# Index scores of twelve query tiles computed beside the first group's key selection, kept in memory, and loaded tile by tile in the first layer

## The chip, the cores and the metric

The kernel runs on one core of a Trainium2 chip. Its time is the device time of one launch in microseconds (us). Engines are named as the profile names them: PE is TensorE (matmuls), PEld its weight loads, DVE is VectorE, ACT is ScalarE, POOL is GpSimd, SP is SyncE, which here only issues DMAs (SPq is its queue).

## What is computed

One sequence of 2048 tokens of width 128 passes through two layers. The first is an attention in which each query attends to 64 keys picked by a cheap index score, and to the last 64 keys; the second is a plain attention and a mixture of experts. The part that the change touches is this:

```
q_idx = x @ wqi.T + bqi                       # [2048, 64]
k_idx = x[:, :A] @ wki.T + bki                # A = 1984 keys
idx_scores = relu(einsum('bse,bae->bsa', q_idx, k_idx))
_, top_idx = top_k(idx_scores, 64)            # 64 keys for each query
```

The kernel does not gather. It makes a mask from the 64 best scores and adds a large negative number to the scores of all other keys before the exponential.

## The kernel before

Queries are handled in four groups of 512, each of four tiles of 128 queries. For one tile of queries the index scores against all 2048 keys are four chunks of 512 columns: one f32 matmul each (`index_chunk`, L971; two instructions in the trace, so a chunk is two records). DVE copies a chunk from the PSUM to the tile `sw`, with relu and a small tie-breaker added (`copy_index_scores`, L1527), and takes the 8 best of each of 16 stripes (`scan_chunk`, L1541). After four chunks `take_top` finds the 64th best value (L1549 to L1551), writes the mask `Mq` (L1554) and signals `s_mq` (L1556). SP then transposes the mask by DMA into `MT` (`transpose_mask`, L490). `sw` exists once, so the next tile's scores can only be written after the mask.

The four tiles of the first group are selected ahead of the first layer's attention: there PE, ACT and POOL have next to nothing to do but those 16 chunks on PE. The tiles of group g + 1 are selected during the attention of group g. The attention of a group is 64 steps (`group`): four score matmuls (L1048), 16 small matmuls that add the mask (L1057), and the weighted values of two steps earlier (`weighted_values`, L1071). ACT takes two exponentials for each step (L766). The index chunks of tile i of the next group are issued behind steps 8, 19, 29 and 39 and the three steps after each (`TILE_STARTS`), into the bank `Mi`, and DVE's program has its scans at the same steps.

Every 16 steps PE has finished one quarter of the heads of the group and its accumulator `Po[:, 0]` must be copied away by DVE (`copy_outputs`, L1641) before the first weighted values of the next quarter. These copies stand in DVE's program at steps 17, 33 and 49, and the fourth at the start of the next group, where the tail of the previous group follows (normalise L1646, project L1096, residual L1660, statistics L1673, steps 2 to 7). DVE works strictly in the order of its program, which for one group is:

```
s = 8      four scans and take_top of tile 0
s = 17     copy_outputs, quarter 0
s = 19     four scans and take_top of tile 1
s = 29     four scans of tile 2
s = 33     copy_outputs, quarter 1, then take_top of tile 2
s = 39     four scans and take_top of tile 3
s = 49     copy_outputs, quarter 2
s = 51     compare_counts
```

Of the kernel before, what the change touches and what calls it, by code (L numbers as in the profile page):

```python
# [5 lines left out]
F32 = mybir.dt.float32  # L6
BF16 = mybir.dt.bfloat16
I32 = mybir.dt.int32
ALU = mybir.AluOpType
# [43 lines left out]

SLOT_TILES = TILES + E
GATHERS = 4
SHIFTS = 3 * TILES * H
SHIFT_STORES = 16 * (P // H)
HALVES = 2
# [51 lines left out]
def build(nc, in_, out):  # L110
    ctx = ExitStack()
    with ctx:
# [144 lines left out]
        X = SX[:, 4:6, :]  # L257
        Mi = Po[:, 1, :]

        def index_bank(t, c):  # L260

            return Sp[:, c, :] if t < TPG else Mi

        def working(keys):

            return keys.rearrange("p (b r i) -> p b r i", r=BLOCKS, i=KEY_BLOCK)[
# [4 lines left out]
        kd_ = [nc.dram_tensor(f"k_rows{a}", [D, SLOTS, S], BF16).ap() for a in range(2)]  # L271
        md = [nc.dram_tensor(f"shift_rows{a}", [H, 3, S], BF16).ap() for a in range(2)]

        token_rows = nc.dram_tensor("token_rows", [S, 2 * D], F32).ap()


        s_x = [sem(f"tokens_loaded{g}") for g in range(GROUPS)]
        s_w = sem("weights_loaded")
        s_moe_w = sem("expert_weights_loaded")
        s_const = sem("constants_ready")  # L280
# [53 lines left out]
        s_rc = sem("routing_constants_ready")  # L334
        s_g_ps = sem("gate_scores_ready")
        s_lg = sem("gate_scores_copied")
        s_rank_ps = sem("token_ranks_ready")
        s_place = sem("one_hot_and_sums_then_slot_rows_ready")
        s_rows = sem("token_rows_stored")
        s_w1s = sem("first_layer_copied")  # L340
        s_w2s = sem("second_layer_copied")
        s_xsT_ps = sem("slot_tile_transposed")
        s_xsT = sem("slot_tile_scaled")
        s_h_ps = sem("hidden_ready")
# [1 line left out]
        s_y_ps = sem("expert_output_ready")  # L346
        s_ys = sem("expert_output_copied")
        s_gat = [sem(f"slot_tile_gathered{i}") for i in range(GATHERS)]
        s_map = sem("slot_numbers_summed")
        s_index = sem("slot_sources_then_targets_ready")  # L350
        s_out = sem("results_scattered")
        s_chain = sem("vector_chain")
        s_enough = sem("masked_keys_compared")
# [34 lines left out]
        def _(sp):  # L388
# [70 lines left out]
            def load_q(G, hh, rows=True, shifts=True):  # L459
# [15 lines left out]
                if shifts:  # L475
# [5 lines left out]
                    for hx in range(2):  # L481
                        sp.dma_start(QA[64 * hx + KQ:64 * hx + KROWS, js, :], shift_rows[hx][:, js, cols]
                                     ).then_inc(s_qa[hh], 16)

            def transpose_mask(t):
                sp.wait_ge(s_mq, t + 1)
                g, tt = divmod(t, TPG)
                if g >= 2 and tt == 0:
                    sp.wait_ge(s_qk, GUNITS * (g - 1))
                sp.dma_start_transpose(MT[:, g % 2, :, tt * P:(tt + 1) * P], Mq[:, t % 2, :]  # L490
                                       ).then_inc(s_mt[t % 2], 16)
# [32 lines left out]
            sp.wait_ge(s_win, TILES)  # L524
            for g in range(GROUPS):
                for t in range(TPG):
                    transpose_mask(g * TPG + t)
                    if t == 1:
                        load_q(g, 0)
                load_q(g, 1)  # L530
                sp.wait_ge(s_cflag, g + 1)
                fine = sp.value_load(fli[0:1, g:g + 1], min_val=0, max_val=1)
                with sp.If(fine == 0):
                    for hh in range(PASSES):
                        sp.wait_ge(s_qa[hh], 64 * (g + 1))
                    careful(0, [g], care[g])
                    reload_shifts(0, g, care[g].qa)
            for g in range(GROUPS - 1):
                store_keys(1, g)
                store_queries(1, g)  # L540
# [39 lines left out]
        def _(pool):  # L580
# [88 lines left out]

            pool.wait_ge(s_rows, 16 * GROUPS)  # L670
            pool.wait_ge(s_qk, 2 * LUNITS)
            pool.wait_ge(s_index, 1)
            for j in range(SLOT_TILES):
                if j >= GATHERS:
                    pool.wait_ge(s_gat[j % GATHERS], 16 * (j // GATHERS))
                nc.gpsimd.indirect_dma_start(slots[:, j, :], None, token_rows,
                                             bass.IndirectOffsetOnAxis(slot_source[:, j:j + 1], 0)
                                             ).then_inc(s_gat[j % GATHERS], 16)
            pool.wait_ge(s_index, 2)
# [8 lines left out]
        def _(act):  # L688
# [79 lines left out]

            act.wait_ge(s_w, 16 * WEIGHT_LOADS)
            prologue()  # L770
            attention(0)
            second_tokens(0)
            for g in range(GROUPS):
# [29 lines left out]
        def _(pe):  # L803
# [161 lines left out]

            def index_chunk(t, c):
                i = COPIES * t + c
                last = i - (COPIES if t < TPG else 1)
                if last >= 0:
                    pe.wait_ge(s_idx, last + 1)  # L970
                mm(index_bank(t, c)[:, 0:CHUNK], qiT[:, t * P:(t + 1) * P], kiT[:, c * CHUNK:(c + 1) * CHUNK],  # L971
                   start=True, stop=True).then_inc(s_idx_ps, 1)

            def transpose_comparison(g):

# [124 lines left out]
            def group(G):  # L1100
                a, g = divmod(G, GROUPS)
                if a == 0:
                    for i in range(2):
                        pe.wait_ge(s_mt[i], 16 * 2 * (g + 1))
                for s in range(GSTEPS):
                    scores(G, s)
                    if s >= 2:
                        weighted_values(G, s - 2)
                    elif g:
                        weighted_values(G - 1, GSTEPS + s - 2)  # L1110
                    if g:
                        if s in TAIL_OUTPUTS:
                            tail_outputs(G - 1, TAIL_OUTPUTS.index(s))
                        if s == TAIL_TRANSPOSE:
                            tail_transpose(G - 1)
                        if s == TAIL_PROJECT:
                            tail_project(G - 1)
                    if a == 0 and g + 1 < GROUPS:
                        if s == TILE_STARTS[0] and g:
                            pe.wait_ge(s_res, G)  # L1120
                        if chunk_at(s):
                            tile, c = chunk_at(s)
                            index_chunk((g + 1) * TPG + tile, c)
                        if s == COMPARE_STEP:
                            pe.wait_ge(s_idx, COPIES * TPG * (g + 2))
                            transpose_comparison(g + 1)
                        if s == GSTEPS - 1:
                            care_for(g + 1)
# [59 lines left out]
            pe.wait_ge(s_w, 16 * WEIGHT_LOADS)  # L1188
            pe.wait_ge(s_init, 1)
            prologue()  # L1190
            for t in range(1, TPG):
                for c in range(COPIES):
                    index_chunk(t, c)
            pe.wait_ge(s_idx, 4 * TPG)
            transpose_comparison(0)
            care_for(0)
            attention(0)
# [24 lines left out]
            last.then_inc(s_map, 1)  # L1222

            def transpose_slots(j):
                pe.wait_ge(s_gat[j % GATHERS], 16 * (j // GATHERS + 1))
# [3 lines left out]

            def hidden(j):  # L1230
                pe.wait_ge(s_xsT, j + 1)
                pe.wait_ge(s_w1s, j + 1)
                if j >= 2:
                    pe.wait_ge(s_h, j - 1)
                for c in range(4):
                    last = mm(Sp[:, j % 2, c * P:(c + 1) * P], w1s[:, j % 2, c * P:(c + 1) * P], xsT[:, j % 2, :],  # L1236
                              start=True, stop=True)
                last.then_inc(s_h_ps, 1)

            def output(j):  # L1240
                pe.wait_ge(s_h, j + 1)
                pe.wait_ge(s_w2s, j + 1)
# [19 lines left out]
        def _(dve):  # L1262
# [268 lines left out]
            def scan_chunk(t, c):  # L1531

                i = COPIES * t + c
                dve.wait_ge(s_idx_ps, i + 1)
                if c == 0 and t:
                    dve.wait_ge(s_mq, t)
                copy_index_scores(c, index_bank(t, c)).then_inc(s_idx, 1)
                dve.wait_ge(s_idx, i + 1)
                for n in range(CHUNK_STRIPES):
                    at = c * CHUNK_STRIPES + n  # L1540
                    last = v.max(cand[:, 8 * at:8 * at + 8], sw[:, c * CHUNK + n:(c + 1) * CHUNK:CHUNK_STRIPES])  # L1541
                if c == COPIES - 1:
                    link(last)
# [255 lines left out]
            for half in range(2):  # L1799
# [9 lines left out]

            link(v.tensor_scalar(expert_i[:, :], expert_f[:, :], float(E - 1), None, ALU.min))  # L1810

            dve.wait_ge(s_map, 1)
            summed = Sp[:, 2, 0:SLOT_TILES]
            v.tensor_scalar(slot_source[:, :], summed, -1.0, 0.0, ALU.add, ALU.max).then_inc(s_index, 1)
# [3 lines left out]
            v.tensor_copy(slot_target[:, :], filled[:, :]).then_inc(s_index, 1)  # L1818

            def first_layer(j):  # L1820

                e = dve.value_load(expert_i[0:1, j:j + 1], min_val=0, max_val=E - 1)
                if j >= 2:
                    dve.wait_ge(s_h_ps, j - 1)
                v.tensor_copy(w1s[:, j % 2, :], w1[:, bass.ds(e, 1), :].rearrange("p a h -> p (a h)")
                              ).then_inc(s_w1s, 1)
                return e

            def second_layer(j, e):
                if j >= 2:  # L1830
                    dve.wait_ge(s_y_ps, j - 1)
                v.tensor_copy(w2s[:, j % 2, :], w2[:, bass.ds(e, 1), :, :].rearrange("p a c d -> p (a c d)")
                              ).then_inc(s_w2s, 1)

            dve.wait_ge(s_moe_w, 32 * E)
            dve.wait_ge(s_qk, 2 * LUNITS)
# [43 lines left out]
```

## Time and profile before

| | |
|---|---|
| median of 3 runs | 1366.3 us (1364.12 to 1366.41) |
| profiled execution: its own time | 1366.38 us |
| its span, first to last instruction | 1364.6 us |
| granted TensorE clock, mean | 0.937 |
| first group's selection | about 69.7 to 146 us |
| first layer's attention | about 150 to 710 us |

The span is 1.8 us shorter than the execution's time. A share of busy time tells little here, since the stages have different limits; the first layer's attention is read step by step from the timeline.

### The profile page before, as it was taken

The page shows a single profiled execution, that of the slowest core. Times are in us where ns is not written, and L with a number is a line of the kernel's source. Part 1 is how long each engine was busy: PE and PEld are TensorE (multiplying, and loading weights), DVE is VectorE, ACT ScalarE, POOL GpSimd, SP SyncE. Part 2 cuts the span into 40 slices and gives each one's busy share as a digit, 9 for nine tenths or more (in the row PEclk, how much of TensorE's full clock was granted, in tenths as well). Part 3 has the DMA queues.
Part 4 walks back from the last instruction along what each step waited for, and adds up shares of the span by engine and source line. Part 5 has one row for each costly group of instructions (what it writes and reads, how often), then busy time and mean ns, then how long its engine had stood idle before and what let it go on. Part 6 is the DMA issues. An engine that isn't in the chain of part 4 may idle for free.

```text
span 1364.6 us, 27668 instructions
## 1 busy us (share of the span) xinstructions
PE 1188.5 (87%) x11414; PEld 336.5 (25%) x11416; DVE 497.9 (36%) x2070; ACT 1028.1 (75%) x980; POOL 82.6 (6%) x93
## 2 busy tenths in 40 slices
PE   4842599999999999999996599999999999998485
PEld 2410122222222222222223111121111112211485
DVE  5899278606880678130006300010001003100543
ACT  2300488898789788989993399989999998998042
POOL 2100000000000000010002100000000001000076
PEclk9955699999999999999998799999999999999588
DMA  2752101101102011000002680000000001000041
GB/s 74 207 82 43 30 17 30 33 15 15 32 18 30 2 32 30 18 15 2 2 1 94 152 194 13 1 13 12 2 13 1 13 1 27 33 1 1 15 90 36
DMA packets 74709, 49.16 MB, mean 36 GB/s; under 512 B 42303, under 2 KB 70977, under 8 KB 74567
## 3 DMA queue, kind: packets, MB, share of 16 engines
q1 hardware_dynamic: 72646, 43.02, 13.9%
q0 software_dynamic: 1920, 4.20, 1.5%
q8 instruction: 95, 1.56, 0.5%
q14 instruction: 48, 0.39, 0.1%
HBM read 22.10 MB, written 16.65 MB: 28 GB/s over the span
## 4 chain that ended last, share of the span: by engine, by line
PE 65%; DVE 11%; issue 10%; ACT 9%; DMA 2%; POOL 1%; SPq 1%; POOLq 0%; DVEq 0%; ACTq 0%
PE Po L1071 28%; PE SX L1048 18%; ACT Pb L766 9%; PE SX L1057 7%; PE Po L971 3%; DVE cand L1541 3%; PE Po L1083 1%; PE SX L1236 1%; PE Po L1246 1%; DVE sw L1527 1%; DVE cand L1550 1%; POOL out L682 1%; PE Po L1096 1%; DVE Mq L1554 1%; DVE top L1549 1%
## 5 line engine op out<-in xcount | busy, mean ns | idle before, releaser
L766 ACT ACTIVATE Pb<-SX 128x1024 f32<-128x1024 f32 (+1 forms) x854 | 959.2, 1206 | 194.2 <-PE SX L1057 158.7
L1071 PE MATMUL Po<-Pb,VA 128*9 128x512 f32 x4096 | 537.6, 597 | 6.7 <-DVE OT L1641 4.7
L1048 PE MATMUL SX<-QA,KA 51*128 51x512 bf16 x2048 | 406.3, 388 | 31.2 <-ACT Pb L766 21.2
L1641 DVE COPY OT<-Po 128x512 f32<-128x512 f32 x32 | 22.1, 692 | 574.6 <-PE Po L1071 533.9
L1048 PEld LDWEIGHTS SX<-QA,KA 51*128 51x128 bf16 x2048 | 94.7, 93 | 512.8 <-ACT Pb L766 424.8
L1541 DVE MAX8 cand<-sw 128x8 f32<-128x32 f32 x1024 | 122.6, 195 | 2.2
L1057 PE MATMUL SX<-MT,masking 32*32 32x512 bf16 x4096 | 112.5, 388 | 0.7 <-issue 0.7
L1071 PEld LDWEIGHTS Po<-Pb,VA 128*9 128x9 f32 x4096 | 61.5, 88 | 172.7 <-issue 159.0
L605 POOL TENSOR_TENSOR rs<-ve,mhalf 128x12 f32<-128x12 f32 (+2 forms) x7 | 14.6, 2085 | 1056.6 <-DVE ve L1293 1056.6
L1527 DVE SCALAR_TENSOR_TENSOR sw<-Po,xy 128x512 f32<-128x512 f32 x48 | 33.2, 691 | 65.9 <-PE Po L971 62.8
L971 PE MATMUL Po<-kiT,qiT 64*128 64x512 f32 x96 | 53.9, 641 | 0.0
L1057 PEld LDWEIGHTS SX<-MT,masking 32*32 32x32 bf16 x4096 | 35.3, 88 | 74.8 <-issue 74.8
L789 ACT ACTIVATE attT<-SX,colb 128x128 f32<-128x128 f32 x24 | 11.0, 457 | 55.8 <-PE SX L1228 55.8
L971 PE MATMUL SX<-kiT,qiT 64*128 64x512 f32 x32 | 27.6, 972 | 25.7 <-DVE sw L1527 25.2
L1549 DVE MAX8 top<-cand 128x8 f32<-128x64 f32 (+3 forms) x112 | 36.7, 327 | 3.7
L1554 DVE TENSOR_SCALAR_CACHE_REDUCE Mq<-sw,top 128x2048 bf16<-128x2048 f32 x16 | 37.5, 2346 | 0.6
L1550 DVE MATCH_REPLACE8 cand<-top,cand 128x64 f32<-128x64 f32 (+3 forms) x112 | 34.7, 310 | 0.0
L1236 PE MATMUL SX<-attT,KA 128*128 128x128 f32 x192 | 27.1, 288 | 0.0
L1646 DVE RECIPROCAL rec<-Po 128x16 f32<-128x16 f32 x32 | 8.2, 257 | 51.3 <-PE Po L1083 51.3
L1246 PE MATMUL Po<-KA,Pb 128*128 128x128 f32 x192 | 26.1, 282 | 0.0
L977 PE MATMUL Po<-ident,fl 128*1 128x128 f32 x4 | 1.2, 296 | 28.2 <-DVE fl L1563 28.2
L1083 PE MATMUL Po<-ident,OT 128*128 128x128 f32 x128 | 21.6, 294 | 4.3 <-DVE att L1647 3.3
(219 smaller groups left out, 625.9 us busy)
## 6 DMA issues: line engine op xcount, KB each, us to landing
QA<-q_rows SPq DMA_DIRECT2D x32, 192.0 KB
KA<-k_rows SPq DMA_DIRECT2D x14, 384.0 KB, 10.9
k_rows<-Ks SPq DMA_DIRECT2D x40, 128.0 KB, 1.8
q_rows<-Qs SPq DMA_DIRECT2D x40, 128.0 KB, 1.9
MT<-in_w SPq DMA_DIRECT2D x16, 256.0 KB, 6.5
token_rows<-xy SPq DMA_DIRECT2D x4, 512.0 KB, 3.3
xy<-in_x SPq DMA_DIRECT2D x4, 256.0 KB, 3.5
k_rows<-Mq SPq DMA_DIRECT2D x8, 128.0 KB, 1.9
```

The lines of the kernel that those rows point to most:

```text
L766: nc.scalar.activation(Pb[:, u % WRING:u % WRING + w, :], SX[:, u % RING:u % RING + w, :], ACT.Exp).then_inc(s_exp, 1)
L971: mm(index_bank(t, c)[:, 0:CHUNK], qiT[:, t * P:(t + 1) * P], kiT[:, c * CHUNK:(c + 1) * CHUNK], start=True, stop=True).then_inc(s_idx_ps, 1)
L1048: last = mm(SX[:, u % RING, :], KA[rows, j, kt * P:(kt + 1) * P], QA[rows, j, :], start=True, stop=a == 1, skip_group_check=True)
L1057: last = mm(SX[KEY_BLOCK * b:KEY_BLOCK * (b + 1), (4 * m + R) % RING, :], masking[rows, rows], MT[rows, g % 2, BLOCKS * g4 + b, :], start= ...
L1071: last = mm(Po[32 * R:32 * R + VW, 0, :], VA[:, BLOCKS * g4 + rr, 4 * hq + R, :], Pb[:, (4 * m + R) % WRING, :], start=(r == 0), stop=(r = ...
L1236: last = mm(Sp[:, j % 2, c * P:(c + 1) * P], w1s[:, j % 2, c * P:(c + 1) * P], xsT[:, j % 2, :], start=True, stop=True)
L1246: last = mm(Po[:, j % 2, 0:D], hT[:, j % 2, c * P:(c + 1) * P], w2s[:, j % 2, c * D:(c + 1) * D], start=(c == 0), stop=(c == 3), skip_grou ...
L1527: return v.scalar_tensor_tensor(out=sw[:, cols].rearrange("p (b n) -> p b n", n=P), in0=bank[:, 0:CHUNK].rearrange("p (b n) -> p b n", n=P ...
L1541: last = v.max(cand[:, 8 * at:8 * at + 8], sw[:, c * CHUNK + n:(c + 1) * CHUNK:CHUNK_STRIPES])
L1549: link(v.max(top8[:, :], best))
L1550: link(v.match_replace(best, top8[:, :], best, TAKEN))
L1554: link(v.tensor_scalar(Mq[:, t % 2, :], sw[:, :], top8[:, 7:8], None, ALU.is_lt, ALU.add, accum_out=masked_keys[:, t:t + 1]))
```

## The change

The index scores of the tiles of groups 1 to 3 (twelve tiles, 48 chunks) are now computed while DVE selects the first group's tiles. `KEPT_BESIDE` says how many of the twelve follow the chunks of each first-group tile on PE: 3, 4, 4 and 1. They go through the two banks of `X`; ACT applies relu and copies each chunk to `Pb`, where three tiles have room; SP stores each tile (1 MB) to a DRAM tensor. In the attention SP loads one tile (1 MB) into `sw` after the mask of the tile before, and DVE adds the tie-breaker in place of the copy from the PSUM. Five semaphores of the last stage are merged into others; that moves no instruction.

```diff
@@ SP
+            def keep_index_scores(n):
+                sp.wait_ge(s_kept, COPIES * (n + 1))
+                first = COPIES * (n % KEPT_BUFFERS)
+                sp.dma_start(index_rows[n].rearrange("p (c q) -> p c q", q=CHUNK), Pb[:, first:first + COPIES, :]
+                             ).then_inc(s_x[n % KEPT_BUFFERS], 16)
+
+            def load_index_scores(t):
+                n = t - TPG
+                if n == 0:
+                    for i in range(KEPT_BUFFERS):
+                        sp.wait_ge(s_x[i], KEPT_DONE)
+                sp.wait_ge(s_mq, t)
+                sp.dma_start(sw[:, :], index_rows[n]).then_inc(s_again, 16)
...
             for g in range(GROUPS):
                 for t in range(TPG):
+                    if g == 0:
+                        for n in range(sum(KEPT_BESIDE[:t]), sum(KEPT_BESIDE[:t + 1])):
+                            keep_index_scores(n)
                     transpose_mask(g * TPG + t)
+                    if g and t + 1 < TPG:
+                        load_index_scores(g * TPG + t + 1)
...
+                if g + 1 < GROUPS:
+                    load_index_scores((g + 1) * TPG)
@@ ACT
+            for k in range(COPIES * KEPT_TILES):
+                n, c = divmod(k, COPIES)
+                act.wait_ge(s_kept_ps, k + 1)
+                if n >= KEPT_BUFFERS and c == 0:
+                    act.wait_ge(s_x[n % KEPT_BUFFERS], 16 + 16 * (n // KEPT_BUFFERS))
+                nc.scalar.activation(Pb[:, COPIES * (n % KEPT_BUFFERS) + c, :], X[:, k % 2, :], ACT.Relu
+                                     ).then_inc(s_kept, 1)
+            for i in range(KEPT_BUFFERS):
+                act.wait_ge(s_x[i], KEPT_DONE)
             attention(0)
@@ PE
+            def index_chunk_to_keep(k):
+                t, c = divmod(k, COPIES)
+                if k >= 2:
+                    pe.wait_ge(s_kept, k - 1)
+                mm(X[:, k % 2, :], qiT[:, (TPG + t) * P:(TPG + t + 1) * P], kiT[:, c * CHUNK:(c + 1) * CHUNK],
+                   start=True, stop=True).then_inc(s_kept_ps, 1)
...
                     if a == 0 and g + 1 < GROUPS:
-                        if s == TILE_STARTS[0] and g:
-                            pe.wait_ge(s_res, G)
-                        if chunk_at(s):
-                            tile, c = chunk_at(s)
-                            index_chunk((g + 1) * TPG + tile, c)
                         if s == COMPARE_STEP:
-                            pe.wait_ge(s_idx, COPIES * TPG * (g + 2))
+                            if g:
+                                pe.wait_ge(s_res, G)
                             transpose_comparison(g + 1)
...
-            for t in range(1, TPG):
-                for c in range(COPIES):
-                    index_chunk(t, c)
+            for t in range(TPG):
+                if t:
+                    for c in range(COPIES):
+                        index_chunk(t, c)
+                for k in range(COPIES * sum(KEPT_BESIDE[:t]), COPIES * sum(KEPT_BESIDE[:t + 1])):
+                    index_chunk_to_keep(k)
             pe.wait_ge(s_idx, 4 * TPG)
+            pe.wait_ge(s_kept, COPIES * KEPT_TILES)
@@ DVE
-                dve.wait_ge(s_idx_ps, i + 1)
                 if c == 0 and t:
                     dve.wait_ge(s_mq, t)
-                copy_index_scores(c, index_bank(t, c)).then_inc(s_idx, 1)
+                if t < TPG:
+                    dve.wait_ge(s_idx_ps, i + 1)
+                    copy_index_scores(c, Sp[:, c, :]).then_inc(s_idx, 1)
+                else:
+                    dve.wait_ge(s_again, 16 * (t - TPG + 1))
+                    kept = sw[:, c * CHUNK:(c + 1) * CHUNK].rearrange("p (b n) -> p b n", n=P)
+                    v.tensor_tensor(kept, kept, tie[:, c * BLOCKS:(c + 1) * BLOCKS, :], ALU.add).then_inc(s_idx, 1)
                 dve.wait_ge(s_idx, i + 1)
```

PE ahead of the attention, before; L971 is `index_chunk`, L873 turns a flag:

```order
L971 MATMUL SX<-kiT,qiT 128x512 x4
L873 MATMUL SX<-ident,fl 1x128
L971 MATMUL SX<-kiT,qiT 128x512 x12
L977 MATMUL Po<-ident,fl 1x128
```

The same place now; L1001 is `index_chunk`, L1008 `index_chunk_to_keep`:

```order
L1001 MATMUL SX<-kiT,qiT 128x512 x4
L904 MATMUL SX<-ident,fl 1x128
L1008 MATMUL SX<-kiT,qiT 128x512 x12
L1001 MATMUL SX<-kiT,qiT 128x512 x4
L1008 MATMUL SX<-kiT,qiT 128x512 x16
L1001 MATMUL SX<-kiT,qiT 128x512 x4
L1008 MATMUL SX<-kiT,qiT 128x512 x16
L1001 MATMUL SX<-kiT,qiT 128x512 x4
L1008 MATMUL SX<-kiT,qiT 128x512 x4
```

The chunks that DVE waits for (L1001) now stand behind those to keep, and the attention's PE program loses its 48 index matmuls, one behind each of 48 steps.

SP in the selection of group 1 (beside the attention of group 0), before; L490 is `transpose_mask`, L473 and L482 are `load_q`:

```order
L490 DMA_TRANSPOSE MT<-Mq 128x16x128 x2
L473 DMA QA<-q_rows 48x4x512 x2
L482 DMA QA<-shift_rows 3x4x512 x2
L490 DMA_TRANSPOSE MT<-Mq 128x16x128 x2
```

The same place now; L498 is `load_index_scores`, L505 `transpose_mask`:

```order
L498 DMA sw<-index_scores 128x2048
L505 DMA_TRANSPOSE MT<-Mq 128x16x128
L498 DMA sw<-index_scores 128x2048
L505 DMA_TRANSPOSE MT<-Mq 128x16x128
L498 DMA sw<-index_scores 128x2048
L474 DMA QA<-q_rows 48x4x512 x2
L483 DMA QA<-shift_rows 3x4x512 x2
L505 DMA_TRANSPOSE MT<-Mq 128x16x128
L498 DMA sw<-index_scores 128x2048
L505 DMA_TRANSPOSE MT<-Mq 128x16x128
```

The load for a tile is issued behind the transpose of the mask of the tile before it, on the same queue.

## Rows read from the trace of the kernel before

**Rows 1.** The page: busy time, the chain that ended last by line, costliest group
```profile
span 1364.6 us, 27668 instructions
PE 1188.5 (87%) x11414; PEld 336.5 (25%) x11416; DVE 497.9 (36%) x2070; ACT 1028.1 (75%) x980; POOL 82.6 (6%) x93
L766 ACT ACTIVATE Pb<-SX 128x1024 f32<-128x1024 f32 (+1 forms) x854 | 959.2, 1206 | 194.2 <-PE SX L1057 158.7
L971 PE MATMUL Po<-kiT,qiT 64*128 64x512 f32 x96 | 53.9, 641 | 0.0
```

**Rows 2.** Timeline, steps without a chunk (start us, us, engine, line)
```profile
163.90 0.43 PE L1057 MATMUL SX<-MT,masking 32*32 32x512 bf16 x16
...
165.85 0.43 PE L1057 MATMUL SX<-MT,masking 32*32 32x512 bf16 x16
...
162.51 9.72 ACT L766 ACTIVATE Pb<-SX 128x1024 f32<-128x1024 f32 x10 [0.43 <-PE SX L1057]
```

**Rows 3.** Timeline, steps with an index chunk (in brackets: idle before, releaser)
```profile
172.56 0.43 PE L1057 MATMUL SX<-MT,masking 32*32 32x512 bf16 x16
...
175.39 0.43 PE L1057 MATMUL SX<-MT,masking 32*32 32x512 bf16 x16
175.94 1.94 ACT L766 ACTIVATE Pb<-SX 128x1024 f32<-128x1024 f32 x2 [0.89 <-PE SX L1057]
```

**Rows 4.** Timeline, copy of quarter 1 in group 0, and the waits
```profile
231.30 0.69 DVE L1641 COPY OT<-Po 128x512 f32<-128x512 f32 x1
232.14 1.05 PE L1071 MATMUL Po<-Pb,VA 128*9 128x512 f32 x8 [0.82 <-DVE OT L1641]
PE Po L1071 <- DVE OT L1641: 2.4, 3, 0.8
```

**Rows 5.** Timeline of DVE, one tile of the first group's selection
```profile
69.74 0.69 DVE L1527 SCALAR_TENSOR_TENSOR sw<-SX,xy 128x512 f32<-128x512 f32 x1
...
79.97 0.27 DVE L1549 MAX8 top<-cand 128x8 f32<-128x64 f32 x1
...
88.79 0.69 DVE L1527 SCALAR_TENSOR_TENSOR sw<-SX,xy 128x512 f32<-128x512 f32 x1
```

**Rows 6.** Timeline, start of group 1: tail, then tile 0
```profile
313.98 0.43 PE L1057 MATMUL SX<-MT,masking 32*32 32x512 bf16 x16
314.27 0.87 DVE L1673 BATCH_NORM_STATS2 st<-xy 128x6 f32<-128x128 f32 x4
336.30 0.09 DVE L1556 MEMSET Mq<- 128x32 uint32 x1
```

**Rows 7.** One line (ns min/median/max; landing us): mask transposes, then token rows
```profile
L490 SPq DMA_TRANSPOSE MT<-Mq x16: 1317/1803/3592, 88.8 to 551.3; - x16
DMA to landing us min/median/max: 4.3/4.4/5.7
token_rows<-xy SPq DMA_DIRECT2D x4, 512.0 KB, 3.3
DMA to landing us min/median/max: 2.9/3.3/4.0
```

**Rows 8.** Windows (PE, PEld, DVE, ACT, POOL busy; PEclk, DMA share, GB/s)
```profile
72.00:78.00 6.00, 4.14 (x4) 1.00 (x4) 5.93 (x39) 0.00 (x0) 0.00 (x0) 0.52 1.03 158
1158.50:1162.50 4.00, 3.76 (x29) 0.57 (x25) 1.46 (x9) 4.00 (x4) 0.00 (x0) 1.00 1.00 339
69.70:88.80 19.10, 7.31 (x8) 1.79 (x8) 18.20 (x94) 0.00 (x0) 0.00 (x0) 0.57 0.71 104
156.00:161.00 5.00, 5.00 (x54) 0.68 (x52) 0.00 (x0) 3.12 (x4) 0.00 (x0) 0.50 0.00 0
```

**Rows 9.** Timeline: SP's shift stores; four chunks at full clock; one at 0.5
```profile
83.14 5.14 SPq L445 DMA_DIRECT2D shift_rows<-OT  x8
65.25 3.70 PE L971 MATMUL SX<-kiT,qiT 64*128 64x512 f32 x8 [0.52 <-DVE mx L1388]
75.54 2.07 PE L971 MATMUL SX<-kiT,qiT 64*128 64x512 f32 x2 [0.45 <-DVE sw L1527]
```

More of the change, by code:

```diff
@@ L55 @@
 GATHERS = 4
+KEPT_TILES = TILES - TPG
+KEPT_BUFFERS = 3
+KEPT_DONE = 16 + 16 * KEPT_TILES // KEPT_BUFFERS
+KEPT_BESIDE = (3, 4, 4, 1)
 SHIFTS = 3 * TILES * H
@@ L258, in build @@
         Mi = Po[:, 1, :]
-        def index_bank(t, c):
-            return Sp[:, c, :] if t < TPG else Mi
         def working(keys):
@@ L272, in build @@
         md = [nc.dram_tensor(f"shift_rows{a}", [H, 3, S], BF16).ap() for a in range(2)]
+        index_rows = nc.dram_tensor("index_scores", [KEPT_TILES, P, S], F32).ap()
         token_rows = nc.dram_tensor("token_rows", [S, 2 * D], F32).ap()
-        s_x = [sem(f"tokens_loaded{g}") for g in range(GROUPS)]
+        s_x = [sem(f"tokens_loaded_then_index_scores_stored{g}") for g in range(GROUPS)]
         s_w = sem("weights_loaded")
@@ L336, in build @@
         s_lg = sem("gate_scores_copied")
-        s_rank_ps = sem("token_ranks_ready")
-        s_place = sem("one_hot_and_sums_then_slot_rows_ready")
+        s_rank_ps = sem("token_ranks_then_slot_numbers_ready")
+        s_kept_ps = sem("index_scores_to_keep_ready")
+        s_kept = sem("index_scores_to_keep_copied")
+        s_again = sem("kept_index_scores_loaded")
+        s_place = sem("one_hot_and_sums_then_slot_rows_then_sources_then_targets_ready")
         s_rows = sem("token_rows_stored")
-        s_w1s = sem("first_layer_copied")
-        s_w2s = sem("second_layer_copied")
+        s_ws = sem("first_and_second_layer_copied")
         s_xsT_ps = sem("slot_tile_transposed")
@@ L671, in _ @@
             pool.wait_ge(s_qk, 2 * LUNITS)
-            pool.wait_ge(s_index, 1)
+            pool.wait_ge(s_place, 4)
             for j in range(SLOT_TILES):
@@ L678, in _ @@
                                              ).then_inc(s_gat[j % GATHERS], 16)
-            pool.wait_ge(s_index, 2)
+            pool.wait_ge(s_place, 5)
             for j in range(SLOT_TILES):
@@ L967, in index_chunk @@
                 i = COPIES * t + c
[L968 to L971, printed above, removed]
+                if t:
+                    pe.wait_ge(s_idx, i - COPIES + 1)
+                mm(Sp[:, c, :], qiT[:, t * P:(t + 1) * P], kiT[:, c * CHUNK:(c + 1) * CHUNK],
                    start=True, stop=True).then_inc(s_idx_ps, 1)
+            def index_chunk_to_keep(k):
[4 more added lines that the diff above has]
+                   start=True, stop=True).then_inc(s_kept_ps, 1)
             def transpose_comparison(g):
@@ L1190, in _ @@
             prologue()
-            for t in range(1, TPG):
-                for c in range(COPIES):
-                    index_chunk(t, c)
+            for t in range(TPG):
+                if t:
+                    for c in range(COPIES):
+                        index_chunk(t, c)
+                for k in range(COPIES * sum(KEPT_BESIDE[:t]), COPIES * sum(KEPT_BESIDE[:t + 1])):
+                    index_chunk_to_keep(k)
             pe.wait_ge(s_idx, 4 * TPG)
+            pe.wait_ge(s_kept, COPIES * KEPT_TILES)
             transpose_comparison(0)
@@ L1221, in _ @@
                           stop=(t == TILES - 1), skip_group_check=True)
-            last.then_inc(s_map, 1)
+            last.then_inc(s_rank_ps, 1)
             def transpose_slots(j):
@@ L1231, in hidden @@
                 pe.wait_ge(s_xsT, j + 1)
-                pe.wait_ge(s_w1s, j + 1)
+                pe.wait_ge(s_ws, 2 * j + 1)
                 if j >= 2:
@@ L1241, in output @@
                 pe.wait_ge(s_h, j + 1)
-                pe.wait_ge(s_w2s, j + 1)
+                pe.wait_ge(s_ws, 2 * j + 2)
                 if j >= 2:
@@ L1810, in _ @@
             link(v.tensor_scalar(expert_i[:, :], expert_f[:, :], float(E - 1), None, ALU.min))
-            dve.wait_ge(s_map, 1)
+            dve.wait_ge(s_rank_ps, 2)
             summed = Sp[:, 2, 0:SLOT_TILES]
-            v.tensor_scalar(slot_source[:, :], summed, -1.0, 0.0, ALU.add, ALU.max).then_inc(s_index, 1)
+            v.tensor_scalar(slot_source[:, :], summed, -1.0, 0.0, ALU.add, ALU.max).then_inc(s_place, 1)
             link(v.tensor_scalar(filled[:, :], summed, 0.0, float(1 << 20), ALU.is_equal, ALU.mult))
@@ L1817, in _ @@
                                         op1=ALU.add))
-            v.tensor_copy(slot_target[:, :], filled[:, :]).then_inc(s_index, 1)
+            v.tensor_copy(slot_target[:, :], filled[:, :]).then_inc(s_place, 1)
             def first_layer(j):
@@ L1825, in first_layer @@
                 v.tensor_copy(w1s[:, j % 2, :], w1[:, bass.ds(e, 1), :].rearrange("p a h -> p (a h)")
-                              ).then_inc(s_w1s, 1)
+                              ).then_inc(s_ws, 1)
                 return e
@@ L1832, in second_layer @@
                 v.tensor_copy(w2s[:, j % 2, :], w2[:, bass.ds(e, 1), :, :].rearrange("p a c d -> p (a c d)")
-                              ).then_inc(s_w2s, 1)
+                              ).then_inc(s_ws, 1)
             dve.wait_ge(s_moe_w, 32 * E)
```

2 lines of the change are left out of this document (removed).

## The prediction

> **What bounds the kernel now.** I read the page first. PE is busy for 87% of the span and ACT for 75%, and the idle time of ACT ahead of its exponentials (L766) is 158.7 us spent waiting for the masked scores of PE (L1057) [rows 1]. Shares over the whole span do not say what a removed matmul is worth, so I went to the timeline of the first layer's attention, step by step. A step without an index chunk lasts 165.85 - 163.90 = 1.95 us, 1.944 over a long stretch, and ACT's ten exponentials there run without a gap (9.72 us for five steps): PE and ACT are level [rows 2]. A step with a chunk lasts 175.39 - 172.56 = 2.83 us and ACT idles for 0.89 us in it [rows 3]. PE does not catch up afterwards: the next step is 1.944 us again. So PE's order sets the end in this stage, and whatever makes PE late by x costs x.
>
> The same holds for a wait. In each of three groups DVE copies quarter 1 too late, since its scan of the fourth chunk of tile 2 stands ahead of the copy; PE idles 0.82 us, 2.4 us in all [rows 4].
>
> DVE itself sets the end only ahead of the attention: one tile takes 88.79 - 69.74 = 19.05 us there, of which the four scans are 10.2 (to 79.97) and the rest 8.8 [rows 5].
>
> **What is removed.** 48 chunks leave the attention (96 records [rows 1]), 2.83 - 1.944 = 0.883 us each: 42.4 us. The late copy of before (3 x 0.82 = 2.5 us) is counted out too, since the next part works it out anew. Together -44.9 us. DVE's own work does not shrink: the add of two SBUF operands has the size of the copy it replaces (128x512 f32, 0.69 us [rows 5]). I take 0.69. At nothing at all the scans would be 2.8 us a tile shorter, 33 us in twelve; but the operation reads as many elements as the old one, so I hold this for no end.
>
> **What a load costs.** Here `sw` matters. Before, a chunk was ready on PE when DVE turned to it. Now DVE must wait from its mask (L1556) until `sw` has been loaded again, because the load may only start after the mask. Call that wait L. SP first issues the transpose of the mask, 1.8 us, and it lands 4.4 us after its issue [rows 7]; the load's megabyte follows on the same queue. Transfers over all 128 partitions ran at 339 GB/s, loads to 48 partitions at 158 GB/s [rows 8]; the load spans 128, so 1.05 MB / 339 = 3.1 us. L = 4.4 + 3.1 = 7.5 us. Lower bound: a store of 512 KB landed in 2.9 us at best [rows 7], the second half adds 1.5, and the transpose's issue 1.8: 6.2 us. Upper bound: 4.4 + 1.05/158 = 11.1 us.
>
> The Trainium skill ("DMA: Bandwidth & Descriptors", section "Rules for kernel authors") says to issue a DMA early, compute, and wait late; this load cannot follow it with one `sw`. Its section "Anatomy of one DMA" gives 2.0 us plus bytes over 436 GB/s, an estimate of 4.4 us for the load and, with 1.8 of issue ahead, 6.2 for L, the same as my lower bound; no trace here shows such a load.
>
> **Where the wait goes.** DVE has 16 x 1.944 = 31.1 us from copy to copy once the chunks are gone; PE's next product starts 0.75 us after a late copy starts.
> - Group 0, quarter 0 to 1: copy 0.75, tile 1 19.05, L, scans of tile 2 10.2, copy 0.75, against 31.1 plus 0.95 of scores ahead of the product: PE stalls L - 1.3 = 6.2 us.
> - Quarter 1 to 2, every group: rest of tile 2 8.8, L, tile 3 19.05, copies 1.5, against 31.1 + 0.75: L - 2.5 = 5.0 us after rounding.
> - Groups 1 and 2, start: tile 0 can begin at 315.15, after the statistics [rows 6], and ends at 334.2; copy until 334.95. PE would want the bank at 313.98 + 10 x 1.944 + 0.36 = 333.8. Stall 1.2 us.
> - Groups 1 and 2, quarter 0 to 1: the mask of tile 0 now ends right at the copy (at 336.3 before [rows 6]), so the load of tile 1 is exposed as well: 2L - 1.95 = 13.05 us. In group 0 tile 0 is done early and hides it.
>
> Sum: group 0 gives 2L - 3.8, groups 1 and 2 give 3L - 3.25 each, together 8L - 10.3: 49.7 us at L = 7.5, 39.3 at 6.2, 78.5 at 11.1. Queued behind the waiting DVE is the copy of the quarter, and PE waits for that; then ACT and all that follows.
>
> **Ahead of the attention.** PE now has 48 more chunks beside 76 us of DVE work, 0.93 us each at full clock (3.70 for four) and 2.07 at 0.5 [rows 9]. The first twelve run at once. SP issues shift stores until 88.3 [rows 9], so the first kept tile lands at about 92.7 (3.1 us of data, 1.3 around it). Only then may ACT and PE go on, with 15 chunks ahead of the first that DVE wants at 107.9 for its third tile. They end at 106.6 at full clock and 123.8 at 0.5. After its idle stretch PE starts at the low clock; in 156 to 161 it was fully busy and still at 0.5, and rose at 161 [rows 8]. About 5 us low, the rest full, and the stores in step: some 5 us late. Bounds 0 and 16; with stores at 158 GB/s, 22. I take +5.
>
> **Clock in the attention.** PE idles 5 to 13 us in six stalls. With light PE work from 69.7 on the granted clock is 0.57 on the mean, 1.2 GHz for most of the stretch [rows 8]. A microsecond at half clock costs at most half a one. A low stretch that DVE's next stall would swallow costs nothing; one behind the last stall of a group does. Three times some 3 us: +4. Bounds 0 and 12. By the Trainium skill ("TensorE: Matmul & The Clock Gate", section "Part 1: The HAM clock gate") the slow clock is what an idle PE falls to and activity lifts it, which would put the charge behind every long stall; the rows here agree for 69.7 to 161.
>
> **Sum** against the execution's own 1366.4 us, which is level with the median of 1366.3: 1366.4 - 44.9 + 49.7 + 5 + 4 = 1380 us.
>
> **Rivals.**
> 1. *The load is short enough (faster).* The mechanism turns at 8L = 44.9 + 10.3 - 9, L = 5.8; without the 9 us of start and clock at 6.9. If the load shares the engines with the transpose instead of following it, L could be 1.8 for its issue ahead plus 3.1 of data, 4.9: stalls 28.9, start 0 to 5, clock 0: 1352 us. For it: the chip's DMA engines are idle in this stage. Against it: the transpose alone fills them (its landing is 4.4), and 3.1 us leaves nothing for the fixed part. Chance 0.17.
> 2. *No measurable change.* L at 6.2 and start and clock together at 5: 1366. Chance 0.11.
> 3. *The loads or stores run at 158 GB/s (much slower).* L = 11.1, start +5 to +22: 1366.4 - 44.9 + 78.5 + 5 + 4 = 1409 or more. For it: every load into the attention's operands ran so. Against: those filled 48 partitions. Chance 0.10.
> 4. *The whole gain stays* (1366.4 - 44.9 + 5 = 1326), if DVE had slack for the waits. It would have to wait less than 1.3 us; the late copies of before say it has none. Inside rival 1's chance, 0.03 of it.
>
> **How the numbers follow.** My forecast, slower by 5 to 30 us with L of 6.6 to 9.5, has 0.62. A change within 0.2% (2.7 us) is what a measurement of this kernel cannot tell from none. Faster 0.17, same 0.11, slower 0.62 + 0.10 = 0.72. The range 1360 to 1402 leaves out rivals 3 and 4 and the better half of 1.
>
> **What would show it.** Steps 8 to 12 of a group at 1.944 us instead of 2.83 (the gain). PE idle before L1071's successor, released by the copy of L1641's successor, in three places in groups 1 and 2 and two in group 0, of about 1, 13 and 5, and 6 and 5 us, with the sum near 50; DVE's add waiting for the DMA `sw<-index_scores` 7.5 us at each load that is exposed. The selection's third tile starting some 5 us after 107.9. I am wrong if L is under 6, if the copies do not hold PE, or if DVE's add is much shorter than 0.69 us.

## The result

The changed kernel takes 1407.7 us (median of 4 runs, 1402.74 to 1410.92) against 1366.36 us: the ratio is 1.0303, interval 1.0270 to 1.0336. It is 41 us slower. I had forecast slower, at 1380 us, with a range up to 1402; the time lies outside it.

The page of the changed kernel, the rows that answer to [rows 1], and the slices of the granted clock (40 equal slices of the span, in tenths of 2.4 GHz):

```profile
span 1406.8 us, 27749 instructions
PE 1234.2 (88%) x11414; PEld 348.1 (25%) x11416; DVE 493.7 (35%) x2070; ACT 1056.8 (75%) x1028; POOL 82.8 (6%) x93
PEclk9955579999979998999999979999999999999588
L788 ACT ACTIVATE Pb<-SX 128x1024 f32<-128x1024 f32 (+1 forms) x854 | 959.2, 1206 | 120.4 <-PE SX L1094 85.7
L1008 PE MATMUL SX<-kiT,qiT 64*128 64x512 f32 x96 | 80.6, 1030 | 0.5 <-DVE fli L1449 0.5
L1579 DVE TENSOR_TENSOR sw<-sw,xy 128x512 f32<-128x512 f32 x48 | 32.5, 678 | 71.2 <-DMA sw<-index_scores 71.1
L1683 DVE COPY OT<-Po 128x512 f32<-128x512 f32 x32 | 22.0, 688 | 579.8 <-PE Po L1108 539.5
```

ACT waits 73 us less for the masked scores (85.7 against 158.7), the add is as long as the copy was (0.678 us), and DVE waits 71.1 us for loads (L1579) in nine places. PE spends 80.6 us on the 48 kept chunks, 1.68 us each.

The difference splits at the first masked scores of the attention (L1057 before, L1094 now). The first and the last of them in the first layer, before and now:

```profile
151.24 0.65 PE L1057 MATMUL SX<-MT,masking 32*32 32x512 bf16 x16
707.24 0.43 PE L1057 MATMUL SX<-MT,masking 32*32 32x512 bf16 x16
```

```profile
182.91 0.65 PE L1094 MATMUL SX<-MT,masking 32*32 32x512 bf16 x16
751.82 0.43 PE L1094 MATMUL SX<-MT,masking 32*32 32x512 bf16 x16
```

They begin **31.7 us late**, where I had +5. From the first to the last it is 556.0 us before and 568.9 us now: **+12.9 us**, where I had +8.8. From there to the end it is 657.4 and 655.0 us.

What happened ahead of the attention is seen in PE's timeline and in the windows of the changed kernel (columns as in [rows 8]):

```profile
69.87 18.54 PE L1008 MATMUL SX<-kiT,qiT 64*128 64x512 f32 x24 [0.55 <-DVE fli L1449]
88.20 7.03 PE L1001 MATMUL SX<-kiT,qiT 64*128 64x512 f32 x8
95.03 27.51 PE L1008 MATMUL SX<-kiT,qiT 64*128 64x512 f32 x32
122.34 7.03 PE L1001 MATMUL SX<-kiT,qiT 64*128 64x512 f32 x8
129.16 27.51 PE L1008 MATMUL SX<-kiT,qiT 64*128 64x512 f32 x32
156.47 7.03 PE L1001 MATMUL SX<-kiT,qiT 64*128 64x512 f32 x8
```

```profile
69.90:88.20 18.30, 18.30 (x24) 6.90 (x25) 17.61 (x91) 6.57 (x11) 0.00 (x0) 0.57 0.70 108
88.20:122.30 34.10, 34.10 (x41) 12.75 (x40) 18.76 (x96) 9.55 (x16) 0.00 (x0) 0.50 0.54 200
122.30:156.50 34.20, 34.20 (x42) 12.78 (x41) 18.20 (x93) 9.56 (x16) 0.00 (x0) 0.50 0.44 150
156.50:170.30 13.80, 13.80 (x17) 4.85 (x15) 11.51 (x75) 2.39 (x4) 0.00 (x0) 0.50 0.41 115
```

PE is busy without a gap for 100 us. It starts at the full clock; at 72.4 us, while it works, the granted clock falls to 0.5 (1.2 GHz) and stays there. Sixteen kept chunks take 27.5 us and the four that DVE wants 7 us, 34.1 us for each tile of the selection, where DVE needs 19.05 [rows 5]. DVE waits 1.4 us for the second tile's chunks and 15.2 us each for the third's and the fourth's, 31.7 in all; the first of the two long ones:

```profile
109.10 0.09 DVE L1598 MEMSET Mq<- 128x32 uint32 x1
124.35 0.69 DVE L1564 SCALAR_TENSOR_TENSOR sw<-SX,xy 128x512 f32<-128x512 f32 x1 [15.17 <-PE SX L1001]
```

The stores hold nothing up: no wait of ACT for a store is in the trace of this stage.

In the attention the mechanism is the one forecast. One load in group 0, on DVE's and PE's timelines; the mask is written, the add waits 7.83 us, the copy comes late, and PE stands and then works at half clock:

```profile
239.65 0.09 DVE L1598 MEMSET Mq<- 128x32 uint32 x1
247.57 0.69 DVE L1579 TENSOR_TENSOR sw<-sw,xy 128x512 f32<-128x512 f32 x1 [7.83 <-DMA sw<-index_scores]
257.84 0.69 DVE L1683 COPY OT<-Po 128x512 f32<-128x512 f32 x1
258.68 1.90 PE L1108 MATMUL Po<-Pb,VA 128*9 128x512 f32 x8 [6.62 <-DVE OT L1683]
```

and the waits from 183 to 755 us of the changed kernel (total, times, longest):

```profile
DVE sw L1579 <- DMA sw<-index_scores: 71.1, 9, 9.0
PE Po L1108 <- DVE OT L1683: 41.5, 5, 14.2
```

### The profile page after: what moved, and what is told of

It is laid out like the page before. It is cut to its first block, busy times and chain, and to the rows that moved or that the text cites. A ratio compares the mean times of both kernels' runs of the same rounds, so it can differ in the third digit from the quotient of the medians.

```text
span 1406.8 us, 27749 instructions
## 1 busy us (share of the span) xinstructions
PE 1234.2 (88%) x11414; PEld 348.1 (25%) x11416; DVE 493.7 (35%) x2070; ACT 1056.8 (75%) x1028; POOL 82.8 (6%) x93
## 4 chain that ended last, share of the span: by engine, by line
PE 52%; DVE 19%; issue 11%; ACT 9%; DMA 5%; POOL 2%; SPq 2%; POOLq 0%; DVEq 0%; ACTq 0%
PE Po L1108 20%; PE SX L1085 13%; ACT Pb L788 9%; DVE cand L1583 6%; PE SX L1008 5%; PE SX L1094 4%; DMA sw<-index_scores 3%; DVE cand L1592 2%; DVE sw L1579 2%; DVE Mq L1596 2%; DVE top L1591 2%; PE Po L1120 1%; PE SX L1001 1%; POOL out L704 1%; PE SX L1273 1%
## 5 line engine op out<-in xcount | busy, mean ns | idle before, releaser
L788 ACT ACTIVATE Pb<-SX 128x1024 f32<-128x1024 f32 (+1 forms) x854 | 959.2, 1206 | 120.4 <-PE SX L1094 85.7
L1108 PE MATMUL Po<-Pb,VA 128*9 128x512 f32 x4096 | 546.2, 606 | 50.2 <-DVE OT L1683 43.8
L1085 PE MATMUL SX<-QA,KA 51*128 51x512 bf16 x2048 | 380.8, 391 | 30.4 <-ACT Pb L788 21.6
L1085 PEld LDWEIGHTS SX<-QA,KA 51*128 51x128 bf16 x2048 | 85.2, 93 | 543.4 <-ACT Pb L788 475.7
L1094 PE MATMUL SX<-MT,masking 32*32 32x512 bf16 x4096 | 113.5, 393 | 0.0
L798 ACT ACTIVATE Pb<-SX 128x512 f32<-128x512 f32 x48 | 28.7, 597 | 88.9 <-PE SX L1008 88.9
L1008 PE MATMUL SX<-kiT,qiT 64*128 64x512 f32 x96 | 80.6, 1030 | 0.5 <-DVE fli L1449 0.5
L627 POOL TENSOR_TENSOR rs<-ve,mhalf 128x12 f32<-128x12 f32 (+2 forms) x7 | 14.6, 2085 | 1101.7 <-DVE ve L1330 1101.7
L1579 DVE TENSOR_TENSOR sw<-sw,xy 128x512 f32<-128x512 f32 x48 | 32.5, 678 | 71.2 <-DMA sw<-index_scores 71.1
L1094 PEld LDWEIGHTS SX<-MT,masking 32*32 32x32 bf16 x4096 | 35.3, 88 | 68.9 <-issue 68.9
L1008 PEld LDWEIGHTS SX<-kiT,qiT 64*128 64x128 f32 x96 | 29.4, 308 | 49.8 <-issue 26.7
L1001 PE MATMUL SX<-kiT,qiT 64*128 64x512 f32 x32 | 24.8, 941 | 0.5 <-DVE mx L1425 0.5
```

The source lines that it names most:

```text
L788: nc.scalar.activation(Pb[:, u % WRING:u % WRING + w, :], SX[:, u % RING:u % RING + w, :], ACT.Exp).then_inc(s_exp, 1)
L1001: mm(Sp[:, c, :], qiT[:, t * P:(t + 1) * P], kiT[:, c * CHUNK:(c + 1) * CHUNK], start=True, stop=True).then_inc(s_idx_ps, 1)
L1008: mm(X[:, k % 2, :], qiT[:, (TPG + t) * P:(TPG + t + 1) * P], kiT[:, c * CHUNK:(c + 1) * CHUNK], start=True, stop=True).then_inc(s_kept_ps, 1)
L1085: last = mm(SX[:, u % RING, :], KA[rows, j, kt * P:(kt + 1) * P], QA[rows, j, :], start=True, stop=a == 1, skip_group_check=True)
L1094: last = mm(SX[KEY_BLOCK * b:KEY_BLOCK * (b + 1), (4 * m + R) % RING, :], masking[rows, rows], MT[rows, g % 2, BLOCKS * g4 + b, :], start= ...
L1108: last = mm(Po[32 * R:32 * R + VW, 0, :], VA[:, BLOCKS * g4 + rr, 4 * hq + R, :], Pb[:, (4 * m + R) % WRING, :], start=(r == 0), stop=(r = ...
```

## The experiments

Each ratio is to the kernel before, run beside it on the same chip. Where a time is set against the changed kernel, it is against the 1407.7 us above. "Theory A" and the rivals are those of the expectation printed ahead of each result.

### 128 rows for the index matmuls

The index operands have 64 rows. Here rows 64 to 127 are zeros, filled by GpSimd; the sums are the same.

```diff
-        kiT = sb("kiT", [IDX, S], F32)
-        qiT = sb("qiT", [IDX, S], F32)
+        kiT = sb("kiT", [P, S], F32)
+        qiT = sb("qiT", [P, S], F32)
...
             nc.gpsimd.memset(VA[:, :, :, :], 1.0).then_inc(s_ones, 1)
             pool.wait_ge(s_ones, 1)
+            nc.gpsimd.memset(qiT[IDX:P, :], 0.0).then_inc(s_ones, 1)
+            pool.wait_ge(s_ones, 2)
+            nc.gpsimd.memset(kiT[IDX:P, :], 0.0).then_inc(s_ones, 1)
...
```

> The changed kernel with the index operands padded by zeros from 64 to 128 rows, so that each index matmul drives all rows of PE; nothing else differs. In the changed kernel PE runs its index matmuls back to back from 69.9 to 170 us, fully busy, and yet at a granted clock of 0.5, and the attention starts 31.7 us late. Theory A (matmuls over half the rows do not lift the clock): now the clock is at 1.0 for most of that stretch, a chunk takes 0.93 instead of 1.71 us, the third tile of the selection starts within 5 us of 107.9, the attention starts at about 152, and the time falls by some 28 us to about 1380. Theory B (the number of rows has nothing to do with it, or the stores set the pace): 0.5 stays, the attention starts near 182 and the time stays at 1408 +- 4.

1382.62 us, ratio 1.0117 (1.0089 to 1.0144): 25 us less than the changed kernel. The same places as above, timeline of PE and windows:

```profile
72.97 11.05 PE L1013 MATMUL SX<-kiT,qiT 128*128 128x512 f32 x24 [0.55 <-DVE fli L1454]
83.86 3.60 PE L1006 MATMUL SX<-kiT,qiT 128*128 128x512 f32 x8
94.54 14.66 PE L1013 MATMUL SX<-kiT,qiT 128*128 128x512 f32 x28 [5.37 <-ACT Pb L802]
112.48 14.57 PE L1013 MATMUL SX<-kiT,qiT 128*128 128x512 f32 x32
```

```profile
73.00:91.00 18.00, 16.18 (x36) 5.91 (x36) 17.31 (x91) 7.17 (x12) 0.00 (x0) 1.00 0.67 110
91.00:109.00 18.00, 14.46 (x28) 5.27 (x29) 17.20 (x94) 8.85 (x15) 0.00 (x0) 0.81 0.98 361
109.00:127.00 18.00, 18.00 (x42) 6.55 (x41) 17.24 (x93) 9.55 (x16) 0.00 (x0) 1.00 0.85 289
```

Sixteen chunks take 14.6 us instead of 27.5. ACT waited 9.2 us for the first store, so PE stood 5.4 us; in that wait the clock fell, at 91.6, and after 6.8 us it came back, at 98.4, while PE worked, which it never did in this stage of the changed kernel. The first masked scores start at 154.5 us, 28.4 earlier; the attention then lasts 572.3 us, 3.4 more than in the changed kernel, since DVE waits 73.9 us for the loads there instead of 71.1 and PE stands 3 us longer for it. Theory A holds. The stores cost one wait but do not set the pace: with 361 GB/s moved in one window, which a mask transpose shares, the transfers ran denser than in the changed kernel (200).

### Two tiles to load into

```diff
-                sp.wait_ge(s_mq, t)
-                sp.dma_start(sw[:, :], index_rows[n]).then_inc(s_again, 16)
+                sp.wait_ge(s_mq, max(t - 1, TPG))
+                sp.dma_start((xT if t % 2 else sw)[:, :], index_rows[n]).then_inc(s_x[3] if t % 2 else s_again, 16)
...
-                    if g and t + 1 < TPG:
-                        load_index_scores(g * TPG + t + 1)
+                    if g and t + 2 < TPG:
+                        load_index_scores(g * TPG + t + 2)
...
```

> The changed kernel with two tiles to load into (sw for even tiles, xT, idle in this stage, for odd ones), so that a tile's load is issued one tile ahead. Theory A (the wait for the load, 71 us on DVE in nine places, is what holds the quarter's copy and PE in the attention): DVE's waits for the load disappear but for one or two short ones, PE's waits for the copy fall from 43.8 us to about 3, the low-clock stretches in the attention are gone, the first layer's attention takes about 556 - 43 = 513 us instead of 569 and the time falls by about 55 us to 1352; the late start of 31.7 us stays. Rival (the stalls have another cause, such as DVE being slower beside DMA traffic): less than 15 us gained.

1353.08 us, ratio 0.9914 (0.9885 to 0.9944): 55 us less than the changed kernel, and a little faster than the kernel before although its attention still starts late: at 176.6 us, 25.4 late, in the profiled execution, the fastest of its four (1345.3 us). The clock held 1.0 up to 90.0 us there. From the first to the last masked scores it is 512.4 us. All waits of DVE for a load in it are one, the first:

```profile
DVE sw L1586 <- DMA sw<-index_scores: 9.0, 1, 9.0
```

PE waits for no copy of a quarter (L1690 here), and the granted clock is 1.0 from 185.6 to 714.6 us. Theory A holds: the single tile `sw` cost the attention 568.9 - 512.4 = 56.5 us.

### The load ahead of the transpose

```diff
-                    transpose_mask(g * TPG + t)
                     if g and t + 1 < TPG:
                         load_index_scores(g * TPG + t + 1)
+                    transpose_mask(g * TPG + t)
```

> The changed kernel with each load issued ahead of the transpose of the mask before it, not behind. Theory A (the wait L is the transpose's issue and data plus the load's own): L falls from 7.9 to about 4.5 us, the stalls by 8 x 3.4 = 27 us less what is already at zero, some 22 us, and some low-clock stretches go with them: 1380. Rival (the load shares its engines with the transpose whatever the order, so it lands as late): L stays above 7 and the time at 1408 +- 5.

1391.04 us, ratio 1.0169 (1.0125 to 1.0214): 17 us less than the changed kernel; I had 28. The same waits as above:

```profile
DVE sw L1579 <- DMA sw<-index_scores: 56.2, 9, 9.0
PE Po L1108 <- DVE OT L1683: 28.2, 6, 10.5
```

The first wait, of 9.0 us, is not changed by the edit. The eight behind a mask are 5.9 us on the mean instead of 7.8. The attention lasts 549.8 us. So the order on the queue counted, but the load alone is longer than my 4.5. With the stalls that the trace puts down to ACT, PE stands 30.6 us in front of weighted values instead of 46.0: 15.4 us less for 1.9 us less of L, a factor of 8 as in my sum.

### The front alone

The twelve tiles are computed, copied and stored, and never loaded; the attention computes its chunks itself, so those scores are computed twice. The edit restores, in the attention, the code of the kernel before:

```diff
+                        if chunk_at(s):
+                            tile, c = chunk_at(s)
+                            index_chunk((g + 1) * TPG + tile, c)
```

> Only the first half of the change: the twelve tiles are computed beside the first selection, copied and stored, but never loaded; the attention computes its index chunks on PE as the kernel before does (the stored scores are computed twice and not used). If the late start and the attention's part are independent and add up: 1366 + 31.7 = 1398, with the attention itself at 556 us as before. If the late start is given back later, or the attention of the changed kernel is slowed by what the front leaves behind, it differs from 1398 by over 5 us.

1394.79 us, ratio 1.0199 (1.0156 to 1.0242): +29 us, within 5 of my 1398. In the profiled execution, the slowest of four that lie between 1390.0 and 1399.6, the masked scores begin at 183.7 us, 32 us late, and the attention lasts 555.5 us. So the front costs what it does whatever follows, and the two parts add up.

### Both mends

The padding to 128 rows and the two tiles to load into, together.

> The changed kernel with both mends: index operands padded to 128 rows, and two tiles to load into. If the two costs are independent, the attention starts 3.3 us later than in the kernel before (154.5 against 151.2, as in the run with 128 rows) and lasts 512.4 us from the first to the last masked step (as in the run with two buffers, 556 before): 1366 + 3.3 - 43.6 = 1326, some 27 us under the run with two buffers alone. If the clock falls for another reason, the start stays late by 15 to 32 us and the time at 1338 to 1355.

1328.08 us, ratio 0.9730 (0.9714 to 0.9746). The attention starts at 155.8 us and lasts 513.0; I had 154.5, 512.4 and 1326 in all. The two costs are independent.

### The front alone with 128 rows

> Only the first half of the change (twelve tiles computed, copied and stored beside the first selection, never loaded; index chunks in the attention as before), with index operands padded to 128 rows. If PE's clock in that stage is the whole of the front's cost, the late start of 31.7 us falls to 3.3 and the time from 1395 to 1366 + 3.3 = 1369. If copies, stores or their traffic also cost something, it is over 1375.

1373.38 us, ratio 1.0061 (1.0044 to 1.0078), 21 us less than the front alone with 64 rows. I had 1369. The start is at 156.5 us, 5.2 late, and the attention lasts 561.4 us instead of 555.5: that part I had not expected, and the control below explains it.

### Earlier stores

```diff
                 sp.dma_start_transpose(MT_parts, Mq_parts).then_inc(s_mst, 16)
+                keep_index_scores(0)
+                keep_index_scores(1)
                 sp.wait_ge(s_mst, 16)
...
```

> The kernel with both mends, and the stores of the first two kept tiles issued while SP waits for the transposed shift parts, ahead of the eight shift stores. In the run with 128 rows ACT waited 9.2 us for the first store, PE stood 5.4 us and fell to half clock for 6.8. If that store is what is left of the late start, it disappears: ACT's wait for the store under 3 us, no low-clock stretch before 125 us, the start at 151 to 152 instead of 154.5, 1323. If the shift stores now come too late for the first query operands, the attention starts later than 155.

1325.37 us, ratio 0.9707 (0.9687 to 0.9728). The clock now stays at 1.0 up to 120.7 us and ACT's waits for stores are 4.0 us in all, but the attention starts at 154.8 (155.8 with both mends alone), not at 151 to 152. The store was not what made most of the late start. The intervals of this ratio and of the one with both mends overlap, so the 2.7 us between them are no shown gain.

### The fills moved

With the padding, the selection itself began late: at 73.0 to 73.6 us in the four kernels whose fills stand behind GpSimd's first power operation, against 69.9. DVE's timeline near 14 us in the kernel with 128 rows, and the same operations in the changed kernel:

```profile
14.22 2.67 DVE L1773 TENSOR_SCALAR xy<-xy 128x2048 f32<-128x2048 int32 x1
16.99 1.66 DVE L1775 TENSOR_SCALAR rank<-rank 128x8 f32<-128x8 int32 x1
```

```profile
14.39 1.23 DVE L1768 TENSOR_SCALAR xy<-xy 128x2048 f32<-128x2048 int32 x1
15.73 0.11 DVE L1770 TENSOR_SCALAR rank<-rank 128x8 f32<-128x8 int32 x1
```

The edit issues GpSimd's two fills ahead of its first power operation, beside DVE's statistics.

> The kernel with both mends and the two early stores, with GpSimd's two fills of zeros (rows 64 to 127 of the index operands) moved ahead of its first power operation. In the three kernels with 128 rows the stage before the selection ends 3.3 us late, and there the two fills (14.3 to 18.9 us) lie beside DVE operations that take 2.67 and 1.66 us instead of 1.23 and 0.11. If the fills slow those two DVE operations down, moving them gives back some 3 us: selection from 69.9 us instead of 73.2, 1322. If the later start has another cause, it stays at 1325.

1323.44 us, ratio 0.9687 (0.9674 to 0.9700). The two fills now lie at 4.8 to 8.5 us:

```profile
4.84 1.80 POOL L633 MEMSET qiT<- 64x2048 f32 x1
6.04 1.75 DVE L1326 BATCH_NORM_STATS2 st<-xy 128x6 f32<-128x128 f32 x8 [0.30 <-DMA xy<-in_x]
6.70 1.80 POOL L635 MEMSET kiT<- 64x2048 f32 x1
14.56 1.23 DVE L1782 TENSOR_SCALAR xy<-xy 128x2048 f32<-128x2048 int32 x1
15.89 0.11 DVE L1784 TENSOR_SCALAR rank<-rank 128x8 f32<-128x8 int32 x1
```

DVE's two operations are short again, the selection begins at 70.1 us, and the attention starts at 151.8 us, 3.0 earlier and 0.6 after the kernel before. This gain is read from the trace; the intervals of the ratios with and without it overlap. **The kernel takes 42 us, 3.1%, less than the kernel before**, as little as any of the study.

### Control: 128 rows in the kernel before

> Control: the kernel before, with nothing of the change, its index operands padded to 128 rows, fills placed early. If the padding has no effect of its own (DVE sets the pace of the selection there, and a chunk in the attention streams the same 512 columns), the time is 1366 +- 2. If 128 rows also shorten the step with a chunk (2.83 us) or the start of the attention, it falls below 1362, and part of what the padding gave in the other runs is not the change's.

1370.72 us, ratio 1.0033 (1.0021 to 1.0045): 4.8 us slower, outside my 2. A step with a chunk lasts 2.93 us instead of 2.83, 48 times 0.11 us, and the attention 561.3 us instead of 556.0. So the padding is no gain of its own; it costs 5 us where chunks stay in the attention, which is also most of the 5.9 us in excess in the front alone with 128 rows.

### The tiles spread otherwise

The kernel with the early fills, with one number changed:

```diff
-KEPT_BESIDE = (3, 4, 4, 1)
+KEPT_BESIDE = (2, 3, 4, 3)
```

> The same kernel as the one with early fills, but with the twelve tiles spread as 2, 3, 4 and 3 over the first group's tiles instead of 3, 4, 4 and 1. If a PE that works until shortly before the attention keeps its clock, the first steps of the attention are at full clock and some 3 us are gained, 1319. If the clock is lost again in the 8 us ahead of the attention, nothing changes: 1322.

1324.9 us, ratio 0.9699 (0.9685 to 0.9712), the same as with 3, 4, 4 and 1. Ahead of the attention the clock falls at 140.6 us and is lifted at 161.1; the first steps of the attention are as slow as before. No gain.

## Why the prediction was wrong

**What bounds the kernel, and what is removed: right.** Steps 8 to 12 of a group last 1.944 us, and with the load hidden (two buffers) the attention fell by 556.0 - 512.4 = 43.6 us, against my 44.9. The add costs 0.678 us, as taken.

**Where the wait goes: right in mechanism and size.** L was 7.8 us, the mean of the eight waits behind a mask, against 7.5. The estimate of 4.4 us for the load stood on a figure that the section "Anatomy of one DMA" of the Trainium skill gives for DMAs issued by GpSimd; SP issues this one, and the trace has 5.7 us from issue to landing, behind the transpose. The sum did not use that estimate.

The stalls in front of the weighted values:

| | forecast | measured |
|---|---|---|
| group 0, quarter 0 to 1 | 6.2 | 6.6 |
| group 0, quarter 1 to 2 | 5.0 | 3.6 |
| groups 1 and 2, start | 1.2 | 1.2, 1.2 |
| groups 1 and 2, quarter 0 to 1 | 13.05 | 14.2, 13.5 |
| groups 1 and 2, quarter 1 to 2 | 5.0 | 2.1, 3.6 |
| sum | 49.7 | 46.0 |

Each of these products starts 0.8 us after the copy does, those of 1.2 and 2.1 too, whose waits the trace puts down to ACT. The second stall of each group is shorter since PE came to it later: 2.2, 2.8 and 1.6 us more than the 31.1 of sixteen steps, time that it had lost at half clock.

**Clock in the attention: mis-sized.** I took +4 of at most 12. It is what is left of the attention's difference: 12.9 + 44.9 - 46.0 = 11.8 us, just under the bound (10.5 with the 43.6 us of the run with two buffers in place of 44.9). I had priced three low stretches; there were six. The step with a long stall took 3.2 us besides the stall, against 1.944, and the next one mostly about as long; the low stretch began in the stall and outlived it (256.7 to 263.6 us for the one shown). I had argued that the next stall of DVE would swallow this. It does so only in part (the 3.6 and 2.1 above).

**Ahead of the attention: this step failed.** I took +5 us and a bound of 16 (22 with slow stores); it was 31.7. The step said "About 5 us low, the rest full", read from the rise at 161 us in [rows 8], where PE was as busy. In this stage the rise never came. Nor did PE start at the low clock, as I had it: it worked without a gap from 69.9 to 170.3 us, the clock fell at 72.4 while it did, and 0.5 held until 191.9, 9 us into the attention. In all four profiles of the front with 64 rows (the changed kernel, two buffers, the load ahead, the front alone) the clock did not rise again before the attention. With 128 rows it came back 6.8 us after it had fallen, and the late start went all but 3.3 us, 3.0 of which went with the fills. My own rows held a warning: from 72 to 78 us the same 64-row chunks already ran at 0.52, with PE busy for 4.14 of 6 us [rows 8]. What I carried over from the attention was a rule of busy time; the index matmuls drive half of the rows. By the Trainium skill ("TensorE: Matmul & The Clock Gate", section "What's actually happening") activity is what releases the throttle. The traces agree only with a narrower reading: here PE fully busy with 64-row matmuls was not enough, and the same matmuls with 128 rows were.

The bound of 16 was worked out at half clock and failed by its arithmetic: it held one late tile. At half clock each tile of the selection has 20 chunks of 1.71 us, 34.1 us, against DVE's 19.05, so the delay of 15 us comes twice, for the third tile and the fourth (1.4 us for the second). The price of a chunk, 2.07 us in [rows 9], is that of one with a pause ahead of it; back to back it is 1.71.

**Rivals.** None of them had the clock of the front as its mechanism; rival 3, slow transfers, gave the nearest time, 1409, for a wrong reason: the store of 1 MB landed 3.9 us after its issue, the load 5.7 (medians).

## What to carry to other kernels

Price work that is moved under another engine's time at the clock that it will have there, and not at that of the place it comes from; here half-height matmuls back to back stayed at 1.2 GHz for the 98 us that they lasted. Ask of every value fetched back from memory whether its buffer is free early enough: here one spare tile, idle in that stage, was worth 55 us. If a delay hits one turn of a loop, count the turns.

## What the runs showed that I had not expected

- Matmuls of 64 rows by 512 f32 columns, back to back, did not lift the granted clock in 98 us; padded with zero rows to 128, they did. How long they hold a clock of 1.0 differs between executions: it fell at 70.9 to 72.4 us in three profiles, and at 90.0, within a wait of 5.8 us, in the one with two buffers. This fits the spread of the runs (8 us for the changed kernel, 11 for two buffers, 3.5 for both mends), but no run tests it.
- At full clock 128 rows are not free: a chunk among the attention's matmuls costs 0.11 us more than one of 64 rows.
- Beside two fills by GpSimd a DVE operation on SBUF took 2.67 us instead of 1.23, and one of 0.11 us took 1.66; beside DVE's statistics the same fills slowed nothing (1.75 us for eight, as without them).
- Stores of 1 MB and a mask transpose together moved 361 GB/s over a window of 18 us, beside PE, DVE and ACT at work.
